# Two of sixteen row tiles are flipped by VectorE instead of TensorE and ScalarE

## The diff under test

Row tiles 3 and 7 are flipped by VectorE: sixteen block transposes for each, one for each pair of 32-row and 32-column quarters, each over 16 blocks of 32 x 32 (512 elements on each of 32 partitions), from `rows` straight to `adjT`. TensorE and ScalarE flip the other fourteen, ten of them laced into the products and four behind them. VectorE does the first half of row 3 after the second product of layer 3, its second half after the norm of group 0, then the first half of row 7, and the second half after the norm of group 1. Loads go in the order 4, 5, 6, 8, 7, 9, 10, 12, 13, 11, 14, 15; loads 7 and 11 wait for VectorE.

```diff
+    DVE_ROWS = (3, 7)
+    PE_ROWS = (0, 1, 2, 4, 5, 6, 8, 9, 10, 12, 13, 11, 14, 15)
+    FLIPS = 2 * len(PE_ROWS)
+    EARLY_FLIPS = FLIPS - 4
-    FLIP_AFTER = [(2, 0), (2, 2), (2, 4), (2, 6), (2, 10), (2, 14), (3, 0), (3, 2), (3, 6), (3, 8), (3, 10), (3, 14)]
+    FLIP_AFTER = [(2, 0), (2, 2), (2, 6), (2, 10), (2, 14), (3, 0), (3, 2), (3, 6), (3, 10), (3, 14)]
...
             def load_T(b, I):
-                if I >= SLOTS:
-
-                    sp.wait_ge(row_flipped, b * 2 * T + 2 * (I - SLOTS + 1))
+                if I - SLOTS in DVE_ROWS:
+                    sp.wait_ge(dve_flipped, b * len(DVE_ROWS) + DVE_ROWS.index(I - SLOTS) + 1)
+                elif I >= SLOTS:
+                    sp.wait_ge(row_flipped, b * FLIPS + 2 * (PE_ROWS.index(I - SLOTS) + 1))
...
-            for I in range(SLOTS, T):
+            for I in (4, 5, 6, 8, 7, 9, 10, 12, 13, 11, 14, 15):
                 load_T(0, I)
...
-                        for I in ((), range(0, 5), range(5, 11), range(11, T))[g]:
-                            keep_row(b + 1, I)
+                        for n in ((), range(0, 4), range(4, 9), range(9, len(PE_ROWS)))[g]:
+                            keep_row(b + 1, PE_ROWS[n])
...
+            def flip_quarters(b, n, quarters):
+
+                I = DVE_ROWS[n]
+                dve.wait_ge(row_loaded[I % SLOTS], T_loaded(b, I))
+                for a in quarters:
+                    for q in range(P // Q):
+                        last = dve.transpose(adjT[q * Q:(q + 1) * Q, :, I * P + a * Q:I * P + (a + 1) * Q],
+                                             rows[a * Q:(a + 1) * Q, I % SLOTS, :]
+                                             .rearrange("p (j c) -> p j c", c=P)[:, :, q * Q:(q + 1) * Q])
+                if P // Q - 1 in quarters:
+                    last.then_inc(dve_flipped, 1)
...
+                if not is_last:
+                    dve.wait_ge(acc_done, b * ACC_ALL + (ACC_L3 + 2))
+                    flip_quarters(b + 1, 0, range(0, 2))
                 for g in range(NG):
                     sum_L3(b, g, result, seen, grp)
                     layer_norm(b, X_L3, g, xb)
+                    if not is_last and g < 2:
+                        flip_quarters(b + 1, g, range(2, 4))
+                        if g == 0:
+                            flip_quarters(b + 1, 1, range(0, 2))
...
+            dve.wait_ge(u_flipped, 2 * NG)
+            for n in range(len(DVE_ROWS)):
+                flip_quarters(0, n, range(P // Q))
```

More of the change, by code:

```diff
@@ L61, in adjacency_stack_kernel @@
     LOADS = T_LOADS + K_LOADS
+    Q = 32
+    DVE_ROWS = (3, 7)
+    PE_ROWS = (0, 1, 2, 4, 5, 6, 8, 9, 10, 12, 13, 11, 14, 15)
+    FLIPS = 2 * len(PE_ROWS)
+    EARLY_FLIPS = FLIPS - 4
     HI_SLOTS, LO_SLOTS = 4, 3
@@ L170, in adjacency_stack_kernel @@
         adjT_ready = sem("adjT_ready")
+        dve_flipped = sem("dve_flipped")
         logits_done = sem("logits_done")
@@ L376, in flip_row @@
                 pe.wait_ge(row_loaded[I % SLOTS], T_loaded(b, I))
+                n = PE_ROWS.index(I)
                 for h in range(2):
-                    if I >= 1:
-                        pe.wait_ge(adjT_ready, b * 2 * T + (2 * (I - 1) + h + 1))
+                    if n >= 1:
+                        pe.wait_ge(adjT_ready, b * FLIPS + (2 * (n - 1) + h + 1))
                     for j in range(T // 2):
@@ L436, in batch @@
                         if i == 0 and q % 2 == 0:
-                            pe.wait_ge(adjT_ready, b * 2 * T + (2 * T - 1 + q // 2))
+                            pe.wait_ge(adjT_ready, b * FLIPS + (FLIPS - 1 + q // 2))
                         if i >= 1 and q % 2 == 0:
@@ L581, in batch @@
                         if (g, k) in FLIP_AFTER and not is_last:
-                            flip_row(b + 1, FLIP_AFTER.index((g, k)))
+                            flip_row(b + 1, PE_ROWS[FLIP_AFTER.index((g, k))])
                         if (g, k) in L3_POST_AFTER:
                             post_L3(L3_POST_AFTER.index((g, k)))
-                for I in range(len(FLIP_AFTER), T):
+                for n in range(len(FLIP_AFTER), len(PE_ROWS)):
                     if not is_last:
-                        flip_row(b + 1, I)
-                    if I == len(FLIP_AFTER):
+                        flip_row(b + 1, PE_ROWS[n])
+                    if n == len(FLIP_AFTER):
                         post_L3(NG - 1)
@@ L596, in out_layer @@
                      wout[:, :], 4 + g % 2).then_inc(post_done, 1)
-            for I in range(T):
+            for I in PE_ROWS:
                 flip_row(0, I)
@@ L614, in keep_row @@
             def keep_row(b, I):
+                n = PE_ROWS.index(I)
                 for h in range(2):
-                    act.wait_ge(row_flipped, b * 2 * T + (2 * I + h + 1))
+                    act.wait_ge(row_flipped, b * FLIPS + (2 * n + h + 1))
                     act.activation(adjT[:, h * T // 2:(h + 1) * T // 2, I * P:(I + 1) * P],
@@ L814, in add_row @@
                     if i == 0:
-                        dve.wait_ge(adjT_ready, b * 2 * T + EARLY * 2)
+                        dve.wait_ge(dve_flipped, (b + 1) * len(DVE_ROWS))
+                        dve.wait_ge(adjT_ready, b * FLIPS + EARLY_FLIPS)
                         dve.tensor_add(work[:, 0, cut:EARLY * P], rows[:, J % SLOTS, cut:EARLY * P],
@@ L819, in add_row @@
                         cut = EARLY * P
-                        dve.wait_ge(adjT_ready, b * 2 * T + 2 * T)
+                        dve.wait_ge(adjT_ready, (b + 1) * FLIPS)
                     dve.tensor_add(work[:, i % WORKS, cut:N], rows[:, J % SLOTS, cut:N],
@@ L1059, in add_row @@
                                     adjT[:, J, 0:cut]).then_inc(pool_added, 1)
-                pool.wait_ge(adjT_ready, b * 2 * T + EARLY * 2)
+                pool.wait_ge(dve_flipped, (b + 1) * len(DVE_ROWS))
+                pool.wait_ge(adjT_ready, b * FLIPS + EARLY_FLIPS)
                 add_row(0)
-                pool.wait_ge(adjT_ready, b * 2 * T + 2 * T)
+                pool.wait_ge(adjT_ready, (b + 1) * FLIPS)
                 add_row(1)
```

## What the kernel has to compute

```python
# L0: K = 0.5 * (adj + adj^T) * sigmoid(U U^T), scaled by rsqrt of its row sums; x = LN(x + w * K x)
# L1: three products h = relu(adj @ (h W + b)); x = LN(x + (h Wout + bout) * mask)
# L2: x = LN(x + (adj @ x / column sums) Wn + x Ws + bias)
# L3: x = LN(x + relu(D (adj + I) D (x Wl3)))
```

## Where the time went without the edit

| what | before |
|---|---|
| time, median of 3 runs | 2501.48 us (2500.66 to 2511.15) |
| profiled execution, its own time | 2506.04 us |
| profiled execution, span in the trace | 2504.1 us |
| TensorE busy | 2319.7 us, 93% |
| VectorE busy | 1762.7 us, 70% |
| ScalarE busy | 1397.1 us, 56% |
| GpSimd busy | 846.2 us, 34% |
| share of the chain that ended last: PE / DVE / ACT / DMA | 74% / 20% / 3% / 1% |
| TensorE transposes (L381), share of that chain | 8% |
| granted TensorE clock, mean | 0.982 |

### One profiled run, no edit

The page is one execution under the profiler, slowest core; times in us unless marked ns, Lnnn a source line. Parts: engine busy times, 40 slices in busy tenths (PEclk is TensorE's granted clock), DMA queues, the critical chain, the costliest instruction groups (busy, mean ns, idle before and its releaser), DMA issues.

```text
span 2504.1 us, 31694 instructions
## 1 busy us (share of the span) xinstructions
PE 2319.7 (93%) x11584; PEld 1303.9 (52%) x11616; DVE 1762.7 (70%) x3726; ACT 1397.1 (56%) x1610; POOL 846.2 (34%) x665
## 2 busy tenths in 40 slices
PE   6899997999989998899988999889998899988998
PEld 5158451584516745167442674427744277442763
DVE  1889538894498944889358893588836988369884
ACT  6567165671666716667166661666626665266750
POOL 1802328023270233702337023460234503255032
PEclk9999999999999999999999999999999999999999
DMA  8500274002740027400373003730037201372000
GB/s 306 185 1 1 76 243 169 1 1 76 259 153 1 1 84 263 141 1 1 108 254 126 1 4 125 258 103 1 30 117 254 89 1 51 110 260 68 1 1 9
DMA packets 70332, 246.08 MB, mean 98 GB/s; under 512 B 40614, under 2 KB 41508, under 8 KB 41508
## 3 DMA queue, kind: packets, MB, share of 16 engines
q1 hardware_dynamic: 70180, 244.08, 28.5%
HBM read 239.86 MB, written 4.19 MB: 97 GB/s over the span
## 4 chain that ended last, share of the span: by engine, by line
PE 74%; DVE 20%; ACT 3%; issue 2%; DMA 1%; POOL 0%; DVEq 0%; POOLq 0%
PE ps L389 28%; DVE work L833 11%; PE ps L401 9%; PE ps L403 9%; PE ps L402 9%; PE ps L381 8%; DVE work L821 5%; PE ps L415 3%; PE ps L505 2%; ACT adjT L619 2%; PE ps L488 1%; PE ps L425 1%; PE ps L492 1%; DMA rows<-in_adj 1%; PE ps L552 1%
## 5 line engine op out<-in xcount | busy, mean ns | idle before, releaser
L931 DVE TENSOR_TENSOR adj_lo<-adjT,adj_hi 128x1024 fp32r<-128x1024 f32 x512 | 638.8, 1280 | 67.9 <-PE ps L403 42.4
L677 ACT ACTIVATE adj_hi<-adjT 128x1024 fp32r<-128x1024 f32 x512 | 540.7, 1059 | 200.2 <-PE ps L403 198.1
L401 PE MATMUL ps<-adj_hi,msg_hi 128*128 128x512 f32 x1024 | 412.4, 403 | 11.7 <-DVE adj_lo L931 9.6
L1045 POOL TENSOR_TENSOR rstd<-var,neghalf 128x4 f32<-128x4 f32 (+1 forms) x136 | 147.1, 1082 | 773.4 <-DVE var L795 685.9
L403 PE MATMUL ps<-adj_hi,msg_lo 128*128 128x512 f32 x1024 | 400.0, 391 | 0.0
L402 PE MATMUL ps<-adj_lo,msg_hi 128*128 128x512 f32 x1024 | 399.3, 390 | 0.0
L638 ACT ACTIVATE ps<-ps 128x1024 f32<-128x1024 f32 x256 | 257.5, 1008 | 200.2 <-PE ps L441 199.7
L1058 POOL TENSOR_TENSOR work<-rows,adjT 128x1024 f32<-128x1024 f32 x128 | 302.3, 2362 | 68.3 <-DMA rows<-in_adj 51.3
L833 DVE SCALAR_TENSOR_TENSOR work<-ps,work 128x1024 f32<-128x1024 f32 x256 | 303.9, 1222 | 26.6 <-ACT ps L638 14.4
L619 ACT ACTIVATE adjT<-ps 128x1024 f32<-128x1024 f32 x256 | 248.6, 1021 | 120.5 <-PE ps L381 120.0
L651 ACT ACTIVATE work<-ps 128x512 f32<-128x512 f32 x96 | 57.2, 595 | 430.4 <-PE ps L389 367.6
(11 more groups left out here) (96 smaller groups left out, 2366.1 us busy)
## 6 DMA issues: line engine op xcount, KB each, us to landing
rows<-in_adj SPq DMA_DIRECT2D x224, 1024.0 KB, 4.9
xa<-in_x SPq DMA_DIRECT2D x32, 128.0 KB, 2.5
out_x<-xb SPq DMA_DIRECT2D x32, 128.0 KB, 5.4
adjT<-in_L_gnn_U SPq DMA_DIRECT2D x1, 128.0 KB, 2.8
w<-in_L_gnn_W SPq DMA_DIRECT2D x2, 64.0 KB
b1b<-in_L_gnn_b SPq DMA_DIRECT2D x1, 64.0 KB
b2b<-in_L_gnn_b SPq DMA_DIRECT2D x1, 64.0 KB
mask<-in_nodemask SPq DMA_DIRECT2D x1, 64.0 KB
```

Source lines behind the costliest of these rows:

```text
L401: pe.matmul(ps[:, g, :], msg_hi[:, k, :], adj_hi[:, h, o, :], start=(k == 0), stop=False)
L677: act.activation(adj_hi[:, n % HI_SLOTS, :, :], piece(n), ACT.Copy).then_inc(hi_ready, 1)
L931: dve.tensor_sub(adj_lo[:, n % LO_SLOTS, :, :], piece(n), adj_hi[:, n % HI_SLOTS, :, :].bitcast(fp32)).then_inc(lo_ready, 1)
```

## A guess before measuring

The chain of loads and flips through slot 3 was to end each seam at about 676 us, changing the seams by 0 in sum; 2501.5 us plus 5 us for the first batch gave 2506 us, range 2484 to 2532.

## On the chip

| | before | after |
|---|---|---|
| time, median | 2504.89 us (2500.66 to 2511.15, 4 runs) | 2546.89 us (2544.17 to 2547.5, 4 runs) |
| span in the trace | 2504.1 us | 2545.1 us |
| granted TensorE clock, mean | 0.982 | 0.969 |
| VectorE busy | 1762.7 us | 1929.2 us |
| ScalarE busy | 1397.1 us | 1368.3 us |

What follows compares the result with a forecast made beforehand.

Steps and rivals of the forecast that it cites:

- This tail could end 3.8 us earlier: At each seam between batches, two rows fewer on TensorE let its last flips end 2 x 1.90 = 3.8 us earlier.
- The chain through slot 3: At each seam, successive loads and flips in one buffer slot end at about 676 us, between -1 and +1 us per seam.
- Flips of rows 11 and 15: Late in each seam, TensorE flips each of these rows in 2.1 us, after its load.
- Half a row on VectorE: In each seam, 8 block operations of 512 elements at an estimated 0.63 us each take about 5.0 us.
- Loads: In each seam, loading a row into slot 3 takes 4.8 us, counted three times.
- hand-overs between the steps: In each seam, a few tenths per hand-over bring the summed 675.4 us to about 676.
- The first batch: Before the first seam, row 7 waits for VectorE's 10 us on row 3; the end comes some 5 us later.
- The clearly slower case: Block operations of 0.9 us add 7 us per seam and 10 in the first batch, about 2560 us; slower: chance 0.34.
- The faster case: Slot 3's loads land quickly enough that TensorE's tail ends each seam last, about 2480 us; faster: chance 0.2.

## Looking back

### Why the prediction was wrong

The measured outcome first. The change costs 42 us because TensorE stands idle at the seam between two batches, waiting for row tiles that can only be loaded once slot 3 of the row buffer is free, and because the flips behind these waits run at a lower clock. Two links of one chain hold that slot: VectorE's flip of row 7, which delays the load of row 11, and TensorE's flip of row 11 as third from last, which delays the load of row 15. Giving row 7 a buffer of its own took the kernel from 2546.89 to 2519.68 us; flipping row 11 in its natural place as well took it to 2473.13 us, 34 us below the kernel before. Moving row 11 behind row 13 with every flip left on TensorE gave 2547.19 us, 40 us above the kernel before. So the late row 11 is enough to spoil the seam by itself. Whether VectorE's hold on the slot would do so with row 11 in its natural place, no run shows. Taken away one after the other, the links have these sizes, as means per seam, with the seam that was followed in brackets: the move of two rows to VectorE with both waits gone -4.4 us (-3.4), the late row 11 5.9 (5.1), VectorE's hold on the slot for row 7 another 3.6 (3.9). The first two differ from their brackets mostly by a higher clock in a product outside the seam, in the kernel of 2473.13 us. The three add up to the measured +5.1 (5.6) by the way they are taken; in another order the shares could be others. In the changed kernel itself the late row 11 is no free choice: its load starts only at 674.22 us, when TensorE has two other rows left.

Point by point, with what was forecast:

- "This tail could end 3.8 us earlier", said of TensorE's last flips, held nearly. With no wait left at the seam it ended 50.7 - 47.3 = 3.4 us earlier, counted from the first flip (669.89 - 622.62 = 47.3).
- The chain through slot 3 (load of row 7, VectorE, load of row 11, its flip, load of row 15, its flip) was the one that the trace shows. The failing step was its sum: it was to end within 1 us of the kernel before, and ended 5.6 us behind it in the seam that was followed. Three of its terms were too small, the flips of rows 11 and 15 most of all.
- Flips of rows 11 and 15 were put at 2.1 us each, from flips in a TensorE that hardly rested (its flips stood idle 15.1 us in the whole run before the change, 61.8 us after). They took 3.13 and 3.69 us: TensorE had stood idle 2.75 and 3.51 us just before, and the granted clock of the stretches around them fell to 0.79 and 0.64. Over the flip of row 11 alone it is 0.60, over that of row 15 alone 0.50, which is the lower of the two levels, 1.2 instead of 2.4 GHz. The weight loads of 128 x 128 in these two flips took 230 ns at the median, instead of 140. This is the largest term, 2.6 us in the seam that was followed. With 20 and 26 transposes that nobody reads placed ahead of the two waits, the clock behind them was 1.00 and the kernel took 2529.19 us, 18 us less, 2.4 us of it per seam. The Trainium skill, TensorE: Matmul & The Clock Gate, Part 1, states that an idle array falls back to half rate. The trace agrees, with the 0.50 and the 230 ns.
- Half a row on VectorE was put at 5.0 us and took 5.7: a block operation of 512 elements came every 0.715 us, not every 0.63. Three times on the chain, 2.2 us.
- Loads were put at 4.8 us and took 5.10, 4.77 and 5.70: 1.2 us. The three terms make 2.6 + 2.2 + 1.2 = 6.0 us; the forecast's 0.6 us for hand-overs between the steps covers some of it.
- The first batch was to end 5 us later; it ended 7.07 us later, and 6.3 and 8.8 us in two other kernels with the same first batch.
- The clearly slower case was tied to block operations of 0.9 us. They took 0.715 us, and the seam was lost all the same, because the links behind VectorE (load, flip, load, flip) were taken for a fixed remainder. That they cost as much without VectorE was not seen: with row 11 late and no flip on VectorE the kernel took 2547.19 us.
- The faster case, "TensorE's tail is what ends last, about 2480 us", exists: 2473.13 us, once both waits on slot 3 are gone.

VectorE's added 166.5 us of work costs next to nothing by itself in the seams: the fastest kernel, with row 7 in its own buffer and row 11 in its natural place, has all of it, and its seam gains 3.4 of the 3.8 us that the move could bring. The first batch's loss has the same form; in the changed kernel VectorE starts row 3 at 19.30 us, when the last constant has landed, ends row 7 at 47.01 us, and the load of row 11, its flip (3.49 us) and the load of row 15 follow one after the other. In the fastest kernel the first batch lost 0.54 us.

### What to carry to other kernels

When work moves to another engine, list for every shared buffer which loads wait for which engine, and add up the longest such chain to its last link: here the same move of two flips gained 34 us or cost 42, by where two loads could start. The last tile of a slot needs as many flips ahead of it as its load takes; one flip of 2 us does not hide a load of 5.7 us. Price work that follows a wait at the clock that the wait leaves behind, not at the one seen in a busy stretch.

### What was not expected of the hardware

VectorE's block operation on 32 partitions x 512 fp32 elements has a mean of 703 ns and is issued every 715 ns: in the chain of the changed kernel 0.70 us of operation and 0.01 us of issue alternate. The subtractions of 1024 fp32 elements (L931 of the kernel before) overlap, with a mean of 1280 ns and one every 1.17 us; the block operations do not. The Trainium skill, Vector Engine (DVE) Microarchitecture Reference, section 3.8, states that the transposing mode sustains one element per cycle and lane. With one size only, the runs here cannot split the 703 ns into a rate and a fixed part.

Behind idle stretches of 2.75 and 3.51 us two rows of sixteen transposes ran at mean granted clocks of 0.60 and 0.50 and took 3.13 and 3.69 us, where a row takes 1.90 us in a busy stretch: these two waits cost another 1.2 and 1.8 us behind them.
